# Head-score products of an attention and expert kernel: the order of the two inner loops over parts and chunks exchanged

## The diff under test

The loop over the four chunk pairs moves outside the loop over the two parts. The same 512 products and 1,024 matmuls are issued, with the same waits as written; the two parts of a chunk pair now follow each other, and so the buffer, chosen by the part, changes with every product.

```diff
                     for gg in range(H):
                         pair = h * 4 + gg
-                        for ri in range(2):
-                            srcq = qrT if ri == 0 else qiT
-                            srck = krT if ri == 0 else kiT
-                            peng = "dve"
-                            for cp in range(4):
+                        for cp in range(4):
+                            for ri in range(2):
+                                srcq = qrT if ri == 0 else qiT
+                                srck = krT if ri == 0 else kiT
+                                peng = "dve"
                                 prslot = ri
                                 prrel = prod_ev[prslot]
                                 e_pr = S.emit(peng, lambda e, prslot=prslot, cp=cp, gg=gg,
```

## What the kernel has to compute

```python
xn = layernorm(x)                                  # x: 2 x 8192 x 1024, f32
q, k, v = xn @ Wq + bq, xn @ Wk + bk, xn @ Wv + bv # each token: H = 4 heads of 1024
c, sn = cos(phase), sin(phase)
qr, qi = q * c, q * sn
kr, ki = k * c, k * sn
scores = (einsum('bshd,bsgd->bshg', qr, kr)        # head against head, inside one token
        + einsum('bshd,bsgd->bshg', qi, ki)) / 32
out = einsum('bshg,bsgd->bshd', softmax(scores), v)
s = swapaxes(out, 1, 2).reshape(b, s, h * d) @ Wo + bo
y = sum over 8 experts of gate * (silu(xn @ W1[e].T) @ W2[e].T)   # gate: top 2, the rest zero
result = x + s * silu(y)
```

## Baseline

| what | value |
|---|---|
| time of the kernel, three runs | 6608.59, 6866.07 and 7355.02 us |
| time of the profiled execution | 6611.36 us |
| span of the slowest core in it | 6609.8 us |
| spans of the eight cores | 6571.2 to 6609.8 us |
| TensorE matmul busy | 5245.5 us (79%) |
| VectorE busy | 1646.6 us (25%) |
| ScalarE busy | 1213.3 us (18%) |

### Its profile

The page is one execution under the profiler, slowest core; times in us unless marked ns, Lnnn a source line. Parts: engine busy times, 40 slices in busy tenths (PEclk is TensorE's granted clock), DMA queues, the critical chain, the costliest instruction groups (busy, mean ns, idle before and its releaser), DMA issues.

```text
span 6609.8 us, 58836 instructions; the slowest of 8 cores (6571.2 to 6609.8 us)
## 1 busy us (share of the span) xinstructions
PE 5245.5 (79%) x22880; PEld 2227.9 (34%) x22880; DVE 1646.6 (25%) x2043; ACT 1213.3 (18%) x2053; POOL 372.0 (6%) x678
## 2 busy tenths in 40 slices
PE   5664666466646664549999999999999999999991
PEld 2122211221122112224444444444444444444440
DVE  2324232422341334141111111111111111111112
ACT  3111211122111212121111111111111111111111
POOL 0000000000000000100101010101010101010100
PEclk9677867786677667769999999999999999999996
DMA  4122522252125212601212121212121212121203
GB/s 91 26 45 45 96 38 38 39 102 39 32 40 96 49 26 44 124 32 26 52 26 51 26 51 26 51 26 52 26 52 26 52 26 51 26 51 26 51 1 124
DMA packets 138927, 314.45 MB, mean 48 GB/s; under 512 B 13474, under 2 KB 50594, under 8 KB 126370
## 3 DMA queue, kind: packets, MB, share of 16 engines
q0 software_dynamic: 121520, 268.50, 23.5%
q1 hardware_dynamic: 17138, 42.18, 1.9%
HBM read 566.50 MB, written 12.58 MB: 88 GB/s over the span
## 4 chain that ended last, share of the span: by engine, by line
PE 74%; DVE 11%; DMA 6%; ACT 4%; issue 4%; DVEq 0%; SPq 0%; ACTq 0%; POOLq 0%
PE PD L823 27%; PE PD L792 27%; PE PD L297 8%; PE PD L438 7%; DVE prod L423 4%; DVE AB L539 4%; PE PD L602 3%; DMA wor<-wo_h 2%; ACT vt_st L501 1%; DMA s_stg<-s_scr 1%; DMA wpan<-wk_p 1%; PE PD L278 1%; PE PB L510 1%; DMA s_scr<-s_stg 1%; ACT AFr L225 1%
## 5 line engine op out<-in xcount | busy, mean ns | idle before, releaser
L792 PE MATMUL PD<-AB 128*128 128x512 bf16 x8192 | 1791.6, 379 | 0.0
L834 DVE SCALAR_TENSOR_TENSOR AFr<-PD,gate,AFr 128x1024 f32<-128x1024 f32 x512 | 657.1, 1284 | 2861.3 <-PE PD L823 2861.3
L799 ACT ACTIVATE AB<-PD 128x512 bf16<-128x512 f32 x1024 | 611.3, 597 | 2910.9 <-PE PD L792 2910.8
L792 PEld LDWEIGHTS PD<-AB 128*128 128x128 bf16 x8192 | 803.4, 98 | 967.0 <-issue 3.3
L823 PE MATMUL PD<-wpan,AB 128*128 128x512 bf16 x4096 | 894.7, 379 | 1.2 <-DVE AFr L834 1.2
L297 PE MATMUL PD<-xnT_f,wpan 128*128 128x512 bf16 x3072 | 759.7, 400 | 83.5 <-DMA wpan<-wq_p 37.0
L438 PE MATMUL PD<-prod,sel_s 128*16 128x512 bf16 x1024 | 480.1, 592 | 363.8 <-DVE prod L423 363.8
L823 PEld LDWEIGHTS PD<-wpan,AB 128*128 128x128 bf16 x4096 | 400.1, 98 | 485.3 <-issue 1.7
L423 DVE TENSOR_TENSOR prod<-AB 128x1024 bf16<-128x1024 bf16 x512 | 344.3, 691 | 794.3 <-PE PD L438 631.4
L823 PE MATMUL PD<-xnT_f,AB 128*128 128x512 bf16 x2048 | 483.8, 379 | 0.0
L297 PEld LDWEIGHTS PD<-xnT_f,wpan 128*128 128x128 bf16 x3072 | 293.0, 101 | 494.7 <-issue 239.7
(11 more groups left out here) (79 smaller groups left out, 1659.8 us busy)
## 6 DMA issues: line engine op xcount, KB each, us to landing
AB<-w1t POOLq DMA_DIRECT2D x256, 256.0 KB, 13.7
wpan<-wk_p POOLq DMA_DIRECT2D x32, 1024.0 KB, 8.7
wpan<-wq_p POOLq DMA_DIRECT2D x32, 1024.0 KB, 8.0
wpan<-wv_p POOLq DMA_DIRECT2D x32, 1024.0 KB, 7.9
wor<-wo_h POOLq DMA_DIRECT2D x64, 512.0 KB, 6.6
wpan<-w2t POOLq DMA_DIRECT2D x128, 256.0 KB, 7.4
x_st<-xr SPq DMA_DIRECT2D x32, 512.0 KB, 4.2
xnT_f<-w2t POOLq DMA_DIRECT2D x64, 256.0 KB, 4.5
```

The lines of the kernel that those rows point to most:

```text
L792: last = S.emit("pe", lambda e, lhs=lhs, dc=dc, pp=pp, g=g: e.matmul(PD[0][:, pp * 512:pp * 512 + 512], lhs, xnT_ffn[:, dc * 2048 + g * 51 ...
L799: e_sil = S.emit("act", lambda e, fc=fc, pp=pp: e.activation(hT[:, fc * 512:fc * 512 + 512], PD[0][:, pp * 512:pp * 512 + 512], AF.Silu), ...
L834: e.scalar_tensor_tensor(acc[:, t16 * 1024:t16 * 1024 + 1024], PD[bi][:], gate[:, t16 * 8 + ex:t16 * 8 + ex + 1], acc[:, t16 * 1024:t16 * ...
```

## Timing with the edit

The kernel now needs 7.2% less time.

The changed kernel took 6137.69 to 6140.24 us, the kernel before 6608.59 to 6627.46 us. The ratio is 0.928 (95% interval 0.922 to 0.933): about 470 us faster.

The account below looks back on a forecast made before the run. The prediction took the handshake between VectorE and TensorE over one product buffer to bound the score stretches, about 840 us in sixteen heads. It summed 6,610 - 390 to about 6,220 us, with a range of 6,130 to 6,310 us.

Parts of the forecast that it names:

- Neither engine is full: Score stretches: a VectorE-TensorE handshake over one buffer sets the time, 1.96 us a round at the low clock, 1.55 at the high.
- The round stays and is shared by two products: Score stretches: two rounds run interleaved, so a product costs 0.98 us at the low clock, 0.78 us at the high one.
- The clock rises in a part of the stretch: Score stretches: denser TensorE gets a higher clock in part; a head takes 31 or 25 us, saving 340 to 440 us.
- The projections behind start less slowly: Projections behind the score stretches: they start less slowly, saving up to about 2 us a head.
- The transfers of the q panels do not become the limit: Score stretches: transfers of the next q panels are already over in most of them, DMA share 0.08.
- The strongest way to the other side: Expert stage, some 3,900 us: 10% slower from lost clock would give about 6,610 us; chance of within 2%, 0.03.

## Looking back

### Why the prediction was right in its direction and its handshake, and wrong in the clock and the sum

The main cause of the measured outcome: before, four successive products used the same one of two buffers, so that VectorE and TensorE worked in turns; now the buffer changes with every product and two rounds run interleaved. A product costs 0.77 us instead of about 1.65 (52.64 / 32). With the alternation alone, in the old loop order, the kernel took 6143.19 us, against 6137.69 us with the change and 6608.59 us before.

- **Neither engine is full; the round through one buffer bounds the score stretch, the part of a head in which TensorE takes its products.** Right. With the new loop order and one buffer for all products nearly every product cost a round of 1.96 us, and the cores took about 115 us more than before (means 6709 and 6595).
- **The round stays and is shared by two products: 0.98 us each at the low clock, 0.78 us at the high one.** Right where it could be seen: 1.54 us for two, 0.77 us each, with VectorE at 0.69 us a product still below it. The low-clock figure never occurred.
- **The clock rises in a part of the stretch, and so the saving is 390 us.** This is the step that failed. The clock rose in the whole of it: 1.00 in the stretch of 24.20 us, where 0.54 was granted before. Every score matmul took at most 383 ns, where the median had been 631. The prediction had worked out the saving at either clock, 340 us at the low and 440 us at the high one, and had taken the average without a row that showed such a mixture. The high one was the case: the sixteen score stretches shrank by 455 us. Of the 65 us missing in this term, 50 are the average, and the rest is mostly that a stretch ends before its last round is complete (24.20 us, where 25 had been reckoned). What the clock is worth in the old handshake was measured by itself: the kernel before with two more matmuls behind each pair, whose results nobody uses, took 6440.78 us, 168 us less. The Trainium skill has the direction of this in "TensorE: Matmul & The Clock Gate", section "Part 1: The HAM clock gate": the default state is throttled and activity releases it. The trace agrees: the denser TensorE was granted 1.00 where the waiting one had 0.54.
- **The projections behind start less slowly, by up to about 2 us a head.** Right: 16.80 to 14.90 us for the q projection between two score stretches, 22 us over all projection matmuls (759.7 to 737.8). But the 390 us gave it no term of its own; with the high clock it belonged on top.
- **The transfers of the q panels do not become the limit.** Right: the wait for them ahead of the projections was 37.0 us before and 35.9 after, and the DMA share in the shorter score stretch is 0.24.
- **The strongest way to the other side: the denser stretches cost clock in the experts.** It did not happen: the same 15,754 matmuls stand in 3,400 us of the expert stage of either kernel, at 1.00.

So the measured 6,137.69 us lies 82 us below the predicted 6,220, and only 8 us above the lower end of the range (6,130): the 65 us of the score stretches and the 22 us of the projections account for it within 5 us. Of the gain of 470 us at least 168 are to be had by the clock without more overlap, and at most 303 are what the overlap adds at the high clock. The two are not independent: with the alternation alone the clock is 1.00 as well, so it is the overlap that brings the clock.

### What to carry to other kernels

Look at what index chooses a buffer: with two buffers chosen by an outer loop, the inner loop runs on one. Two engines that each show long idle time ended by the other, on the same buffer, are the sign. With the two buffers here a product cost half a round, 0.77 us, and that was still more than VectorE's own 0.69 us for it; more buffers than two were not tried. And where TensorE waits in such a handshake at the low clock, sum the shortened loop at either level and decide between them; the average of the two did not occur here.

### What the runs showed of the hardware that had not been expected

Matmuls that do nothing useful made a kernel faster: 1,024 of them, put behind the score matmuls of the kernel before, took 168 us off (6608.59 to 6440.78 us). The serial round of product and matmuls fell from 1.96 to 1.54 us, at a granted clock of 1.00.

The clock stayed at its upper level in the score stretches of the changed kernel although TensorE still waits 0.34 us for a product in every round: none of its 1,024 score matmuls took over 383 ns. In the kernel before, and with one buffer for everything, the stretch shown began with three rounds of 1.54 us, with waits of about 0.95 us, and went on at 1.96 us for the rest, at the lower level.
